# A vision layer with a gated delta rule: V's convolution on VectorE, ScalarE's tables grouped, queues split, TensorE fed during waits

**Profiler page.** How to read it: one execution, slowest core, us unless ns; L and a number is a source line. 1 busy time by engine, 2 the same in 40 slices (tenths; PEclk the granted TensorE clock), 3 DMA queues, 4 the chain that set the end, 5 groups by cost and what they waited for, 6 DMA issues and landing times.

```text
span 200.9 us, 2594 instructions
## 1 busy us (share of the span) xinstructions
PE 134.9 (67%) x932; PEld 86.8 (43%) x932; DVE 112.3 (56%) x229; ACT 101.2 (50%) x153; POOL 43.3 (22%) x63
## 2 busy tenths in 40 slices
PE   7999969917999997915998248002999964462130
PEld 3777445605566664514554037002666642230010
DVE  0111298585788984069999999920442262328172
ACT  0000765995355567689436050000999999632600
POOL 8000012002112223899100901100000012004501
PEclk9999999995799999995899856755555589655555
DMA  6998035301123233300031310421000000000102
GB/s 151 288 317 312 19 99 186 95 0 64 35 86 93 79 94 99 109 21 0 0 59 9 60 10 34 53 38 21 7 0 0 5 0 2 0 0 0 52 0 69
DMA packets 18019, 12.88 MB, mean 64 GB/s; under 512 B 11614, under 2 KB 15406, under 8 KB 18006
## 3 DMA queue, kind: packets, MB, share of 16 engines
q1 hardware_dynamic: 16956, 12.54, 22.4%
q10 hardware_dynamic: 1050, 0.17, 0.5%
HBM read 8.88 MB, written 3.83 MB: 63 GB/s over the span
## 4 chain that ended last, share of the span: by engine, by line
DVE 28%; PE 24%; ACT 17%; issue 14%; DMA 11%; SPq 2%; POOL 2%; POOLq 0%; DVEq 0%; ACTq 0%
PE PB L949 11%; DVE tmp L773 9%; DVE X L776 8%; DVE conv L707 6%; PE PB L935 5%; ACT L604 4%; PE SC L961 3%; DMA w_rows<-Wout 3%; DMA e_rows<-e_sb 3%; ACT squares L604 2%; DMA wlin_sb<-wlin 2%; ACT squares L610 2%; DMA Wt<-w_rows 2%; DMA X<-e_rows 2%; ACT conv L455 1%
## 5 line engine op out<-in xcount | busy, mean ns | idle before, releaser
L707 DVE SCALAR_TENSOR_TENSOR conv<-PB,tap_sb,conv 128x576 f32<-128x576 f32 (+2 forms) x48 | 37.8, 799 | 14.4 <-ACT conv L455 13.2
L949 PE MATMUL PB<-hT,wkq_sb 128*128 128x80 f32 (+3 forms) x132 | 38.4, 445 | 0.8 <-DVE conv L707 0.8
L949 PEld LDWEIGHTS PB<-hT,wkq_sb 128*128 128x128 f32 x132 | 21.6, 197 | 18.0 <-issue 17.1
L773 DVE SCALAR_TENSOR_TENSOR tmp<-X,cs 128x36 f32<-128x36 f32 (+17 forms) x36 | 20.2, 561 | 1.5
L356 POOL TENSOR_TENSOR squares<-KQ 128x592 f32<-128x592 f32 x8 | 9.4, 1178 | 51.1 <-ACT KQ L460 51.1
L1086 PE MATMUL PB<-wo_sb,squares 128*128 128x256 f32 (+1 forms) x40 | 16.3, 557 | 5.3 <-DVE squares L809 5.2
L776 DVE TENSOR_TENSOR X<-X,tmp 128x36 f32<-128x36 f32 (+17 forms) x36 | 18.1, 504 | 1.2
L455 ACT ACTIVATE conv<-PB,tap_sb 128x592 f32<-128x592 f32 x16 | 11.9, 748 | 12.8 <-PE PB L949 12.8
L1067 PE MATMUL PB<-Wt,wkq_sb 37*64 37x37 f32 x192 | 8.2, 298 | 14.5 <-DMA Wt<-w_rows 14.5
L961 PE MATMUL SC<-KQ 128*37 128x74 f32 x256 | 10.8, 242 | 8.0 <-ACT e_sb L466 7.4
L1067 PEld LDWEIGHTS PB<-Wt,wkq_sb 37*64 37x64 f32 x192 | 7.3, 216 | 19.4 <-issue 19.4
(11 more groups left out here) (114 smaller groups left out, 224.2 us busy)
## 6 DMA issues: line engine op xcount, KB each, us to landing
e_rows<-e_sb SPq DMA_DIRECT2D x8, 296.0 KB, 2.3
x_sb<-xT SPq DMA_DIRECT2D x12, 144.0 KB, 3.3
X<-e_rows SPq DMA_DIRECT2D x16, 85.6 KB
wkq_sb<-wk SPq DMA_DIRECT2D x4, 256.0 KB, 5.6
wkq_sb<-wq SPq DMA_DIRECT2D x4, 256.0 KB, 5.8
wlin_sb<-wlin SPq DMA_DIRECT2D x6, 128.0 KB, 3.6
wv_sb<-wv SPq DMA_DIRECT2D x1, 512.0 KB, 6.5
wg_sb<-wg SPq DMA_DIRECT2D x1, 512.0 KB, 4.2
```

What stands on the lines that cost most here:

```text
L707: dve.scalar_tensor_tensor(y[:, :, d:], x[:, :, 0:T - d], tap_sb[:, i:i + 1], y[:, :, d:], ALU.mult, ALU.add).then_inc(tapped, 1)
L773: dve.scalar_tensor_tensor(part, X[:, s:s + 1, 1, s:T].broadcast_to([P, s, rows]), cs[:, s:s + 1], X[:, 0:s, 0, s:s + 1].broadcast_to([P, ...
L949: mm = pe.matmul(flat((c + 2) % 3)[:, lo:hi], wkq_sb[:, x, p, k, h * KD:(h + 1) * KD], hT[:, k, lo:hi], start=(k == 0), stop=(k == DC - 1))
```

**Old kernel.**

| | us |
|---|---|
| median of 3 runs (201.84 to 203.77) | 203.64 |
| the profiled execution's own time | 202.69 |
| its span, first to last instruction | 200.9 |
| busy: PE / DVE / ACT / POOL | 134.9 / 112.3 / 101.2 / 43.3 |
| first scores start | 29.43 |
| last tap of Q and K ends | 75.65 |
| X complete, VectorE goes on | 87.18 |
| last subtraction of the solve ends | 127.88 |
| first output matmul | 139.37 |
| last normed part ends | 174.74 |
| mean granted TensorE clock, 0 to 27 / 27 to 60 / 60 to 90 us | 1.00 / 0.90 / 1.00 |
| the same, 90 to 105 / 105 to 120 / 120 to 150 / 150 to 201 us | 0.77 / 0.80 / 0.56 / 0.60 |
| fused multiplies of the solve (L773), mean of 36 | 0.561 |
| subtractions of the solve (L776), mean of 36 | 0.504 |

**Reference program.**

```python
# 16 images of 3 x 96 x 96 -> T = 37 tokens each (36 patches + class token), D = 256
h = tok(x)                                # patches @ W_lin + b, class token, positions
h = layernorm(h + attn(h))
out = layernorm(h + ffn_int8(h))          # rows quantised to int8, times an int8 weight

def attn(x):                              # H = 8 heads, KD = 128, VD = 64, KS = 4 taps
    beta = sigmoid(x @ Wb) * 2
    alpha = exp(-exp(A_log) * softplus(x @ Wa + dt_bias))
    q, k, v = [silu(causal_depthwise_conv(x @ W, taps)) for W in (Wq, Wk, Wv)]
    q, k = l2norm(q), l2norm(k)
    def step(S, t):                       # 37 steps, state S is VD x KD per image and head
        S = alpha_t * (S - beta_t * (S k_t) k_t^T) + beta_t * v_t k_t^T
        return S, S q_t
    out = scan(step)
    out = out * rsqrt(mean(out^2) + 1e-5) * o_norm_w * silu(x @ Wg)
    return out @ Wo
```

**Modification.** Five things change together.

- V: the three further taps of its four chunks are done by VectorE, straight from PSUM, between the last chunk of Q and the weight casts ahead of the solve. The scaled copies and GpSimd's adds are gone.
- Tables: the softplus decay exp(-A softplus(z)) becomes a power of 1 + exp(-|z|) on GpSimd times an exponential; the square root of the row norms becomes a power on GpSimd; the logarithms and the exponentials of the 8 output parts are done in groups of four.
- Solve: ScalarE makes a scaled copy Ls of each step's column, and VectorE's fused multiply becomes a plain one.
- Queues: a head's scores are stored before the previous head's are read back; the last read of X, and the last store of W, are issued from ScalarE's queue.
- TensorE: it multiplies zeros during the solve and the W round trip (keep_busy), and output projections come later in its order.

```diff
+            def decays():                                      # GpSimd
+                gp.wait_ge(alpha_act, 3)
+                gp.wait_ge(neg_a, 1)
+                gp.tensor_scalar(zexp[:, :], zexp[:, :], 1.0, None, ALU.add).then_inc(alpha_pool, 1)
+                gp.wait_ge(alpha_pool, 1)
+                gp.tensor_tensor(alpha_neg[:, :], zexp[:, :], negA[:, :].broadcast_to([P, T]), ALU.pow).then_inc(alpha_pool, 1)
...
+                gp.tensor_tensor(alpha[:, :, 1:], alpha_neg[:, 1:].unsqueeze(1).broadcast_to([P, T, T - 1]),
+                                 alpha_pos[:, 1:].unsqueeze(1).broadcast_to([P, T, T - 1]), ALU.mult).then_inc(alpha_pool, 1)
...
             def row_norm():
+                gp.wait_ge(solve_pre, 3)
+                gp.tensor_tensor(nk[:, :], n2c[:, :], half_c[:, :].broadcast_to([P, T]), ALU.pow).then_inc(nk_made, 1)
...
-            for h in range(H):
+            square_q(0)
+            square_q(1)
+            decays()
+            for h in range(2, H):
                 square_q(h)
-            v_taps(0)
-            v_taps(1)
             decay(2)
             decay(1)
+            decay(0)
             row_norm()
-            decay(0)
-            v_taps(2)
-            row_out(0)
-            row_out(1)
-            v_taps(3)
-            row_out(2)
-            row_out(3)
+            for j in range(NOUT - 1):
+                row_out(j)
...
+            def scaled_l(first, last):                         # ScalarE
+                for s in range(first, last - 1, -1):
...
+                    act.activation(Ls[:, s, 0:s], X[:, 0:s, 0, s], ACT.Copy, scale=cs[:, s:s + 1]).then_inc(l_scaled, 1)
...
             act.wait_ge(small_loaded, 16 * 5)
+            act.activation(expA[:, :], adt_sb[:, 0:1], ACT.Exp).then_inc(adt_exp, 1)
+            tap0(0)
             act.wait_ge(z_done, 1)
             act.activation(z_sb[:, :].rearrange("p (a n) -> p a n", a=2), SC[0:BETA_ROW + H, :, 0:HTOK], ACT.Copy).then_inc(z_copied, 1)
-            tap0(0)
...
-            act.activation(expA[:, :], adt_sb[:, 0:1], ACT.Exp).then_inc(alpha_act, 1)
             act.wait_ge(z_loaded, 16 * 4)
-            act.activation(zabs[:, :], za[:, :], ACT.Abs, bias=adt_sb[:, 1:2]).then_inc(alpha_act, 1)
...
+            act.activation(zabs[:, :], za[:, :], ACT.Abs, bias=adt_sb[:, 1:2]).then_inc(zabs_made, 1)
+            tap0(6)
+            act.activation(ebeta[:, :], zb[:, :], ACT.Exp, scale=-1.0).then_inc(alpha_act, 1)
+            act.wait_ge(zabs_made, 1)
             act.activation(zexp[:, :], zabs[:, :], ACT.Exp, scale=-1.0).then_inc(alpha_act, 1)
-            act.activation(zln[:, :], zexp[:, :], ACT.Ln, bias=1.0).then_inc(alpha_act, 1)
-            tap0(6)
-            act.activation(alpha[:, :, 1:], zsp[:, 1:].unsqueeze(1).broadcast_to([P, T, T - 1]), ACT.Exp, scale=negA[:, 0:1]).then_inc(alpha_act, 1)
+            act.activation(alpha_pos[:, :], zpos[:, :], ACT.Exp, scale=negA[:, 0:1]).then_inc(alpha_act, 1)
...
+            tap0_v(0)
             silu(15)
             copy_e(6)
-            tap0_v(0)
+            tap0_v(1)
             copy_e(7)
-            shifted_v(0)
-            tap0_v(1)
-            shifted_v(1)
-            act.wait_ge(solve_pre, 1)
-            act.activation(nk[:, :], n2c[:, :], ACT.Sqrt).then_inc(nk_made, 1)
+            tap0_v(2)
+            act.wait_ge(e_stored[(H - 1) % 2], 16 * H // 2)
+            x_read(act, H - 1, 1).then_inc(x_loaded, 16)
+            tap0_v(3)
             silu_v(0)
-            tap0_v(2)
-            shifted_v(2)
             silu_v(1)
             copy_vt(0)
-            tap0_v(3)
-            shifted_v(3)
+            scaled_l(FIRST_STEP, 28)
             copy_vt(1)
+            silu_v(2)
+            silu_v(3)
+            scaled_l(27, 24)
+            copy_vt(2)
+            scaled_l(23, 19)
+            copy_vt(3)
             gate(0, 4)
+            scaled_l(18, 15)
             gate(1, 5)
             gate(2, 6)
+            scaled_l(14, 1)
             gate(3, 7)
...
+            act.wait_ge(wout_made[NOUT - 1], 1)
+            act.dma_start(w_rows[NOUT - 1], Wout[NOUT - 1][:, :, :]).then_inc(w_stored[NOUT - 1], 16)
...
-            square_o(0)
-            square_o(1)
-            log_ss(0)
-            inverse_root(0)
-            square_o(2)
-            log_ss(1)
-            inverse_root(1)
...
+            for i in range(6):
+                square_o(i)
+            for i in range(NPAIR):
+                log_ss(i)
             square_o(6)
-            log_ss(5)
-            inverse_root(5)
+            for i in range(NPAIR):
+                inverse_root(i)
             square_o(7)
+            for i in range(NPAIR, 2 * NPAIR):
+                log_ss(i)
+            for i in range(NPAIR, 2 * NPAIR):
+                inverse_root(i)
             norm1(0)
             norm1(1)
-            log_ss(6)
-            inverse_root(6)
-            log_ss(7)
-            inverse_root(7)
...
+            for c in range(8, 14):                             # VectorE
+                conv_taps(c)
+            dve.wait_ge(alpha_pool, 3)
             dve.wait_ge(zeroed, N_ZEROED)
             dve.tensor_tensor_scan(dec[:, :], alpha[:, :, :].rearrange("p s t -> p (s t)"), diag[:, :], 0.0, ALU.mult, ALU.add).then_inc(decay_scanned, 1)
-            for c in range(8, NCH):
-                conv_taps(c)
+            conv_taps(14)
+            conv_taps(15)
+
+            def v_taps(p):
+                y = v_conv[p][:, :].rearrange("p (n t) -> p n t", t=T)
+                x = flat(p % 3).rearrange("p (n t) -> p n t", t=T)
+                for d in range(1, KS):
...
+                    dve.scalar_tensor_tensor(y[:, :, d:], x[:, :, 0:T - d], tap_sb[:, i:i + 1], y[:, :, d:],
+                                             ALU.mult, ALU.add).then_inc(v_tapped, 1)
...
+            for p in range(NPAIR):
+                v_taps(p)
             out_weights()
             ffn_weights()
...
             def solve(s):
...
+                dve.wait_ge(l_scaled, FIRST_STEP - s + 1)
                 part = tmp[:, 0:s * rows].rearrange("p (s t) -> p s t", t=rows)
-                dve.scalar_tensor_tensor(part, X[:, s:s + 1, 1, s:T].broadcast_to([P, s, rows]), cs[:, s:s + 1],
-                                         X[:, 0:s, 0, s:s + 1].broadcast_to([P, s, rows]), ALU.mult, ALU.mult).then_inc(solve_step, 1)
+                dve.tensor_tensor(part, X[:, s:s + 1, 1, s:T].broadcast_to([P, s, rows]),
+                                  Ls[:, s, 0:s].unsqueeze(2).broadcast_to([P, s, rows]), ALU.mult).then_inc(solve_step, 1)
...
+            def keep_busy(count):                              # TensorE
+                for _ in range(count):
+                    pe.matmul(PO[0][0], warm[:, 0:P], warm[:, :], start=True, stop=True)
...
             pe.wait_ge(ffn_weights_made, 2)
+            for s in range(24, 1, -1):
+                pe.wait_ge(solve_step, steps_before(s))
+                keep_busy(2)
+            pe.wait_ge(wout_made[NOUT - 1], 1)
+            keep_busy(8)
+            pe.wait_ge(w_stored[NOUT - 1], 16)
+            keep_busy(8)
             output(0)
```

More of the change, by code:

```diff
@@ L47 @@
 FIRST_PIECES = ((0, HTOK), (HTOK, 512), (512, NTOK))
-N_FIRST = 11 + NOUT
+N_FIRST = 12 + NOUT
 N_ZEROED = N_FIRST + 3
@@ L115, in vit_layer @@
         z_sb = sb("z_sb", [BETA_ROW + H, NTOK])
-        za, zb, zabs, zexp, zln, zpos, zsp, ebeta, ebeta1, rbeta, beta = [
-            sb(n, [P, T]) for n in ("za", "zb", "zabs", "zexp", "zln", "zpos", "zsp", "ebeta", "ebeta1", "rbeta", "beta")]
+        za, zb, zabs, zexp, zpos, alpha_pos, alpha_neg, ebeta, ebeta1, rbeta, beta = [
+            sb(n, [P, T]) for n in ("za", "zb", "zabs", "zexp", "zpos", "alpha_pos", "alpha_neg", "ebeta", "ebeta1", "rbeta", "beta")]
         expA = sb("expA", [P, 1])
@@ L124, in vit_layer @@
         tmp = sb("tmp", [P, 19 * 18])
+        Ls = sb("Ls", [P, T, T])
+        half_c = sb("half_c", [P, 1])
         Wout = [sb(f"Wout{j}", [P, hi - lo, T]) for j, (lo, hi) in enumerate(OUT_ROWS)]
         Wt = sb("Wt", [ROWS, NCP, H, T])
-        xs = [[sb(f"xs{d}", [P, NTOK]) for d in range(1, KS)], e_sb]
+        v_conv = [conv[(NCH + p) % 3] for p in range(3)] + [sb("v_conv3", [P, NTOK])]
         vT = [sb(f"vT{j}", [P, NSEQ * SEAT]) for j in range(2)]
@@ L134, in vit_layer @@
         gateT = sb("gateT", [P, NPAIR, NTOK])
-        osq, rsl, ssn, rs_o = [[squares[:, NPAIR + k, j * HTOK:(j + 1) * HTOK] for j in range(2)] for k in range(4)]
+        norm_tiles = squares[:, NPAIR:2 * NPAIR, :].rearrange("p q (x t) -> p (q x) t", x=2)
+        osq = [norm_tiles[:, j, :] for j in range(2)]
+        rs_o = [norm_tiles[:, 2 + j, :] for j in range(6)]
         OT = squares[:, 0:NPAIR, :]
@@ L195, in vit_layer @@
         alpha_zeroed = sem("alpha_zeroed")
+        adt_exp = sem("adt_exp")
+        neg_a = sem("neg_a")
+        zpos_made = sem("zpos_made")
+        zabs_made = sem("zabs_made")
         alpha_act = sem("alpha_act")
```

(167 more changed lines are left out.)

29 lines of the change are left out of this document (3 added, 26 removed).

**Effect.** Change in run time: -8.0%.

The changed kernel takes 187.07 us (median of 4 runs, 186.61 to 187.35) where the kernel before took 203.7: a ratio of 0.920, interval 0.914 to 0.926. It is faster by 16.6 us, and 13 us slower than forecast. The profiled execution took 187.35 us over a span of 185.3 us.

The account below looks back on a forecast made before the run. Three engines in turn (TensorE, ScalarE, VectorE) were taken to bound the head loop, VectorE's V work the solve's start, ScalarE's table changes the tail. 203.6 - 8 - 4 - 4 - 14 = 173.6; predicted 174 us, 8 in 10 between 167 and 182.

Parts of the forecast that it names:

- the forecast's four gains: Front minus 8 us, solve minus 4, last store of W minus 4, tail minus 14 after the layer norm's plus 1.
- The front: Ahead of the solve: Q and K taps end near 67 us, the solve starts near 79 instead of 87.2, minus 8 us.
- V and the weights end near 79 and the solve starts there: Ahead of the solve: 9.7 us of V taps and 2.4 us of weight work on VectorE follow Q and K's taps.
- The heads: Loop over heads: one exponential table, powers on GpSimd and an earlier first chunk gain 8 us in all.
- One table change was to stay: In the loop over heads, one ScalarE table change remains, so the gain is given as 8 us of 8.9.
- The solve: Plain multiply 0.05 us cheaper 36 times, GpSimd's adds gone about 3 us, first ScalarE product costs half a us: minus 4.
- The round trip of W: After the solve: the last store of W, 4 us late behind other traffic, goes at once from its own queue: minus 4.
- The tail: Output parts: sixteen ScalarE table changes at 1.28 us become four, minus 15, plus 1 for the layer norm: minus 14.
- The rival of the forecast: Whole kernel 207 us: front gains nothing, lockstep solve plus 8, tail saves only what W loses; chance of slower 0.02.

**Why the prediction was wrong.**

The direction was right, the size was not: 29.6 us were forecast (203.6 to 174) and 16.6 came. **The main cause of what was measured is that two stages gave 17.5 us, the tail 9.3 and the solve 8.2, and the stage in front of the solve gave none, because V's convolution on VectorE and an idle wait of 6.40 us inside it used up the time that the earlier heads had won.** Three of the forecast's four gains fell short by 18.6 us in all (front 9.2, round trip of W 3.7, tail 5.7); the fourth, the solve, brought 4.2 us more than forecast, so luck made the total look better than its parts.

- *The front: forecast minus 8 us, measured plus 1.2.* The step that failed is "V and the weights end near 79 and the solve starts there". It summed VectorE's work (9.7 us of taps and 2.4 of weight casts) and took TensorE and ScalarE to have V ready. They had not: V's second chunk stood behind the last head's scores on TensorE, which waited 3.50 us for ScalarE, and VectorE idled 6.40 us. With that one product moved ahead of the scores the solve started at 83.25 us instead of 88.42, and the kernel took 181.1 to 183.7 us instead of 187.07. From the last tap of Q and K to the start of X it then took 12.0 us, the forecast's 12.1, in part by chance: the weight casts took 1.1 us instead of 2.4, and 1.3 us of idle time stayed.
- *The heads.* The taps of Q and K were to end near 67 us and ended at 71.22 (75.63 before). Two terms failed. The heads won 6.4 us ahead of the scan, where 8.5 were counted on (75.5 to 67): the taps of the 13th and 14th chunks begin at 58.70 us, against 65.14 before. One table change was to stay; ScalarE kept two loads among the heads, 1.28 us each, at 38.49 and 40.38 us, of the four before. And the scan of the decays, 3.00 us on VectorE, ran at 49.58 us before, ahead of an idle time of VectorE's, and now stands at 63.48, just ahead of the last two chunks, whose taps begin 4.4 us earlier than before (66.39 against 70.78): it gave back 2.0 us. The forecast didn't price that move. From the timeline of the kernel before:

```profile
49.58 3.00 DVE L734 TENSOR_TENSOR_SCAN dec<-wlin_sb,diag 128x1369 f32<-128x1369 f32 x1
...
65.14 4.86 DVE L707 SCALAR_TENSOR_TENSOR conv<-PB,tap_sb,conv 128x576 f32<-128x576 f32 x6 [0.78 <-ACT conv L455]
```

- *The solve: forecast minus 4, measured minus 8.2.* The mechanism was right and a size was off: GpSimd's adds were put at 3 us and were worth about 7. With V's convolution back on ScalarE and GpSimd and all else changed, the solve took 43.09 us instead of 35.94, and VectorE's own instructions in it 37.4 us instead of 29.7. The other 1.1 us to the 44.16 before is what the plain multiplies and ScalarE's products bring, where the forecast's 36 times 0.05 less half a microsecond gives 1.3. The trace of the kernel before showed the size: six of its instructions took 1.26 to 1.54 us beside GpSimd's adds, 5.7 us more than the same sizes took undisturbed. Three of them:

```profile
109.99 0.58 DVE L773 SCALAR_TENSOR_TENSOR tmp<-X,cs 128x342 f32<-128x342 f32 x1
...
110.89 4.48 POOL L367 TENSOR_TENSOR conv<-conv,e_sb 128x576 f32<-128x576 f32 x3
...
111.40 1.54 DVE L773 SCALAR_TENSOR_TENSOR tmp<-X,cs 128x342 f32<-128x342 f32 x1
112.97 1.37 DVE L776 TENSOR_TENSOR X<-X,tmp 128x342 f32<-128x342 f32 x1
114.38 1.35 DVE L773 SCALAR_TENSOR_TENSOR tmp<-X,cs 128x340 f32<-128x340 f32 x1
```

  The Trainium skill, "SBUF — State Buffer", section "Who interferes with whom", has VectorE and GpSimd share a pair of ports as an exclusive lock, so that the loser waits out the other's instruction. This case's trace agrees: with V back on GpSimd a subtraction took 1.55 us where it met a 1.68 us add, and ended 0.31 us after it; the one ahead of it took 0.44.
- *The round trip of W: forecast minus 4, measured minus 0.3.* This was misread. The chain of waits of the kernel before leaves the solve at 127.88 us, to go over GpSimd's fourth block of W, and the table of the kernel before and the prediction took that for the solve's end. The timeline has the last subtraction later:

```profile
128.05 0.61 POOL L388 TENSOR_TENSOR Wout<-X,rn 128x185 f32<-128x185 f32 x1 [4.16 <-DVE X L776]
...
131.14 0.20 DVE L776 TENSOR_TENSOR X<-X,tmp 128x36 f32<-128x36 f32 x1
131.37 0.35 DVE L783 TENSOR_TENSOR Wout<-X,rn 128x185 f32<-128x185 f32 x1
```

  The last block was made at 131.72 and its store went out at 132.28. The store had waited half a microsecond, not four; by the wrong boundary three and a half microseconds of the solve had been booked as waiting for a queue. The split did move something. The chain of waits has the last store of W and then the read back into Wt, first in the kernel before:

```profile
132.28 3.60 DMA w_rows<-Wout
...
135.90 3.33 DMA Wt<-w_rows
```

  And in the changed kernel:

```profile
124.78 1.75 DMA w_rows<-Wout
...
126.55 5.39 DMA Wt<-w_rows
```

  The store landed 2.2 us after the last subtraction instead of 4.5, but the read back took 2.1 us longer, so nearly all of it was lost again. In the changed kernel two reads of the block before are issued from 125.54 us, just ahead of this read; that they delay it is argued from the order and not shown by a run.
- *The tail: forecast minus 15, measured minus 9.3.* (For the layer norm behind it plus 1 was forecast, and what follows the stretch grew by 1.0.) That tables bring it was right: with the old alternation put back the stretch from the first output matmul to the last normed part took 34.57 us instead of 26.05, and the kernel 194.85. The step that failed is to subtract twelve loads as if ScalarE stayed the bound. When they went, TensorE's pace set most of the stretch: in the chain of waits nearly all from 132.1 to 141.2 us and from 145.4 to 151.0 is TensorE's, and ScalarE's only 141.3 to 144.8 and 151.0 to 157.4. ScalarE idled 5.24 us for the eighth part alone. TensorE's feeding, which the forecast left out, is part of the 9.3: without it the stretch took 29.61 us, at a granted clock of 0.50 (1.2 GHz) from 132 to 145 us instead of 0.95, and the kernel 192.12. The two need each other: with the sixteen loads back and the feeding kept, the stretch is only 0.8 us shorter than in the kernel before. With the eighth part made earlier that idle time went, and the kernel took 184.94 us, but the stretch took 26.7: the projections of the first half were next in line. What bounds it wholly was not taken further.
- *The rival of the forecast* (207 us) had three parts. A front that gains nothing came true. The solve in lockstep with ScalarE's small products didn't: VectorE's wait for them is 0.6 us in all, and the first step pays it. Nor did a regrouped tail that saves next to nothing. The other queue changes, of the scores and of the last read of X, were not put back in any run, so their share stays open.

The Trainium skill, "ScalarE: Activation LUTs", section "What ACT_TABLE_LOAD costs", gives 1283 ns for a load and about 1380 ns more for a drain with each switch. The 1283 ns are in every row here. The drain is not: with the old alternation put back an activation of 0.54 us starts at 135.01 us, the next load at 135.56 and the next activation at 136.86, so a switch costs 1.30 us, and the measurement decides.

**What to carry to other kernels.**

When work moves to an idle engine, the time of its operations is only half of the sum: follow each operand back to the engine that makes it, and see what stands ahead of it there in the written order. Two engines that share a path give time back when one falls silent, so price the slow instances one by one and not by the mean. And read a stage's end from the last instruction of its own line in the timeline: the chain of waits leaves a stage wherever the later releaser does.

**What else the runs showed of the hardware.**

GpSimd's power goes by the element, and dearly: for 128 x 2 elements it took 0.70 us, for 128 x 3 0.86, for 128 x 37 6.28 (row norms) and 6.30 (decays), some 0.16 us for each element of a row, where GpSimd's plain product of 128 x 37 took 0.27. Both long ones ran beside other work here. And a wait of 3.50 us on TensorE was dear twice: the granted clock was 1.00 (2.4 GHz) from 66 to 72 us and 0.51, about the lower level of 1.2 GHz, from 72 to 79, and the 32 score matmuls behind the wait took 2.19 us. With a chunk of V put ahead of those matmuls the wait was 1.34 us, the clock stayed at 1.00, and they took 1.22.
